# The first layer of a two-layer network worked half by half: where k, v, fc1 and the update of x run

**Trace summary.** The page is one execution under the profiler, slowest core; times in us unless marked ns, Lnnn a source line. Parts: engine busy times, 40 slices in busy tenths (PEclk is TensorE's granted clock), DMA queues, the critical chain, the costliest instruction groups (busy, mean ns, idle before and its releaser), DMA issues. The chain is left out here.

```text
span 2304.0 us, 40435 instructions
## 1 busy us (share of the span) xinstructions
PE 2197.2 (95%) x10494; PEld 1381.0 (60%) x10531; DVE 1829.4 (79%) x4804; ACT 1234.0 (54%) x1664; POOL 1385.3 (60%) x751
## 2 busy tenths in 40 slices
PE   7989998899999999999999999999999999989995
PEld 4656665456565565656556565655556564449884
DVE  7788886788888888888888888888888887765555
ACT  2232323466666566666656666666666664444442
POOL 2112120578787787878778787887878787643331
PEclk9999999999999999999999999999999999999997
DMA  7050202000000100000100000010000000311114
GB/s 241 22 197 1 85 8 96 21 19 14 16 13 16 35 16 14 13 18 17 34 13 13 21 14 16 13 34 17 14 16 13 20 9 8 148 46 48 46 45 135
DMA packets 90230, 91.25 MB, mean 40 GB/s; under 512 B 22212, under 2 KB 74948, under 8 KB 90120
## 3 DMA queue, kind: packets, MB, share of 16 engines
q1 hardware_dynamic: 85800, 81.35, 11.4%
q0 software_dynamic: 4352, 8.99, 1.2%
HBM read 57.37 MB, written 36.33 MB: 41 GB/s over the span
## 5 line engine op out<-in xcount | busy, mean ns | idle before, releaser
L1624 ACT ACTIVATE big<-P 128x1024 f32<-128x1024 f32 x512 | 512.1, 1020 | 109.2 <-PE P L1993 85.5
L2007 PE MATMUL P<-big,V 128*64 128x512 f32 x2048 | 468.8, 599 | 1.0 <-ACT big L1630 1.0
L649 POOL TENSOR_TENSOR spair<-spair,big 128x1024 f32<-128x1024 f32 x192 | 457.4, 2382 | 15.9 <-DVE hp L810 1.3
L649 POOL TENSOR_TENSOR opair<-opair,big 128x1024 f32<-128x1024 f32 x192 | 457.3, 2382 | 15.0
L1031 DVE CUSTOM_DVE_ANT_0 big<-P,near 128x512 f32<-128x512 f32 x512 | 348.8, 681 | 112.2 <-PE P L1977 108.4
L1977 PE MATMUL P<-kq 96*128 96x512 f32 x1008 | 415.5, 433 | 14.2 <-DVE kq L1015 11.1
L1992 PE MATMUL P<-kq 97*128 97x512 f32 x1024 | 411.4, 402 | 5.7 <-issue 2.8
L1034 DVE TENSOR_REDUCE mhalf<-P 128x1 f32<-128x512 f32 x512 | 349.2, 682 | 79.0 <-PE P L1977 68.5
L1993 PE MATMUL P<-kq 128*128 128x512 f32 x1024 | 408.9, 399 | 0.0
L1977 PEld LDWEIGHTS P<-kq 96*128 96x128 f32 x1008 | 181.8, 190 | 214.3 <-issue 114.0
L2007 PEld LDWEIGHTS P<-big,V 128*64 128x64 f32 x2048 | 135.2, 136 | 265.0 <-issue 262.7
(11 more groups left out here) (316 smaller groups left out, 3663.1 us busy)
## 6 DMA issues: line engine op xcount, KB each, us to landing
slots<-later SPq DMA_DIRECT2D x4, 4224.0 KB, 15.5
kq<-auxrows SPq DMA_DIRECT2D x64, 128.0 KB, 2.3
big<-in_wex SPq DMA_DIRECT2D x8, 768.0 KB, 11.4
xt<-slots SPq DMA_DIRECT2D x76, 66.0 KB, 1.8
near<-in_aux SPq DMA_DIRECT2D x64, 64.0 KB, 1.8
big<-yrows SPq DMA_DIRECT2D x8, 512.0 KB, 7.2
wqk_hi<-wparts SPq DMA_DIRECT2D x62, 64.0 KB, 1.8
wqk_lo<-wparts SPq DMA_DIRECT2D x62, 64.0 KB, 1.9
```

What stands on the lines that cost most here:

```text
L649: pool.tensor_tensor(psum8[s][:, :], psum8[s][:, :], pfull[:, j % RING, :], ALU.add).then_inc(S["p_added"], 1)
L1624: act.activation(pfull[:, j, :], banks(2 * (j % 2)), ACT.Exp, scale=DH1 ** -0.5).then_inc(S["exp_done"], 1)
L2007: mm = pe.matmul(P[64 * i:64 * i + 64, 4, :], V1[:, j, s, :], half(pfull[:, j, :], i), start=(j == 0), stop=(j == T - 1))
```

**Starting point.**

| | before |
|---|---|
| time, median of 3 runs | 2314.11 us (2312.39 to 2315.57) |
| the profiled execution's own time | 2305.89 us |
| its span | 2304.0 us |
| mean granted TensorE clock | 0.985 |
| PE busy | 2197.2 us (95%) |
| DVE busy | 1829.4 us (79%) |
| POOL busy | 1385.3 us (60%) |
| ACT busy | 1234.0 us (54%) |

**Computes.**

```python
# layer 0, for each batch; mod gives scale, shift and gate vectors from c
h = layernorm(x) * (1 + ca) + sa
a = layernorm(h) * norm1_g + norm1_b
q, k, v = a @ qkv_w.T                       # 16 heads of 8
q, k = elu(q) + 1, elu(k) + 1
kv, ksum = k.T @ v, k.sum(tokens)           # by head
attn = (q @ kv) / (q @ ksum + 1e-6)
x1 = h + attn @ proj_w.T + proj_b
a = layernorm(x1) * norm2_g + norm2_b
y = x1 + gelu(a @ fc1_w.T + fc1_b) @ fc2_w.T + fc2_b
x = x + ga * y                              # then a routed feed-forward (18 units of 64)
# layer 1: softmax attention with 16 heads over 1024 tokens, then routed experts
```

**Patch.** k and v of layer 0 are written to banks of their own (k to 2 and 3, v to 4 and 5), in the order k of half 0, v of half 0, k of half 1, v of half 1. The minimum, the exponential and the sum of k and of q go by halves. The copy of v out of PSUM moves from VectorE to ScalarE, also by halves. The two halves of `hT` change engines: half 0 is now ScalarE's, half 1 VectorE's. fc1 runs through all four chunks of half 0 and then all four of half 1, where before the halves alternated; fc2 of a half waits for that half's GELUs alone. The three steps of `x += ga * (x1 + fc2_b)` move from VectorE to GpSimd, right behind the inverse root of the second norm. There are fewer `keep_busy` matmuls in four places: 6 to 2, 6 to 2, 5 to 4 and 4 to 1.

```diff
@@ -157,7 +157,7 @@
 YD_AT = NHALF * B
 
 EACH = {"f_moments": 32, "f_eps": 8, "f_rstd": 8, "f_h": 24, "f_xn": 8, "rb_steps": 9 + 2 * T,
-        "k0_mm": T, "q0_mm": NHALF, "num_mm": T, "den_eps": NHALF, "den_inv": NHALF, "o0_tok": NHALF, "o0_turned": NHALF,
+        "k0_mm": 2 * NHALF, "q0_mm": NHALF, **{n: NHALF for n in ("k0_min", "k0_exp", "k0_done", "v0_copied", "q0_min", "q0_exp", "q0_done")}, "num_mm": T, "den_eps": NHALF, "den_inv": NHALF, "o0_tok": NHALF, "o0_turned": NHALF,
         "proj_mm": T, "x1_done": NHALF, "fc1_mm": FC * NHALF, "fc1_act": FC * NHALF, "fc2_mm": T, "xa_done": NHALF,
         "up_mm": CH0 * NHALF, "up_act": CH0 * NHALF, "bcb_mm": (CH0 - 1) * NHALF, "up_gated": (CH0 - 1) * NHALF,
         "downb_mm": CH0 * NHALF, "downb_end": NHALF, "xb_done": NHALF, "modulated": 2 * NHALF}
@@ -648,6 +648,16 @@
                         pool.wait_ge(S["p_added"], (T - 1) * n + j - 1 + ADD_AT)
                         pool.tensor_tensor(psum8[s][:, :], psum8[s][:, :], pfull[:, j % RING, :], ALU.add).then_inc(S["p_added"], 1)
 
+            def x1_to_x(b):
+
+                x1b, tens = tok(A[:, 7, :]), [128, T, D]
+                pool.wait_ge(S["x1_done"], EACH["x1_done"] * (b + 1))
+                pool.tensor_tensor(x1b, tok(A[:, 6, :]), over(biasb[:, 1, :], tens), ALU.add).then_inc(S["x1_bias"], 1)
+                pool.wait_ge(S["x1_bias"], b + 1)
+                pool.tensor_tensor(x1b, x1b, over(modg[:, b, 0, :], tens), ALU.mult).then_inc(S["x1_scaled"], 1)
+                pool.wait_ge(S["x1_scaled"], b + 1)
+                pool.tensor_tensor(tok(xs[:, b, :]), tok(xs[:, b, :]), x1b, ALU.add).then_inc(S["x_ready"], 1)
+
             pool.sem_inc(S["p_added"], ADD_AT)
             pool.sem_inc(S["sum_mm"], SUM_AT)
             pool.memset(v0x[:, :, D:D + 1], 1.0).then_inc(S["v0_ones"], 1)
@@ -660,6 +670,7 @@
                 if b > 0:
                     inverse_root(f"c0{b - 1}")
                 inverse_root(f"a2{b}")
+                x1_to_x(b)
                 if b > 0:
                     inverse_root(f"c1{b - 1}")
                 inverse_root(f"b0{b}")
@@ -817,8 +828,8 @@
                 dve.wait_ge(S[sem], EACH[sem] * b + i + 1)
 
             def hT_half(tag, bank, scale, bias):
-                dve.wait_ge(S["turned"], NHALF * TR_TAGS[tag] + 1)
-                dve.tensor_scalar(half(hT, 0), P[:, bank, :], scale, bias, ALU.mult, ALU.add).then_inc(S["hT_dve"], 1)
+                dve.wait_ge(S["turned"], NHALF * TR_TAGS[tag] + 2)
+                dve.tensor_scalar(half(hT, 1), P[:, bank + 1, :], scale, bias, ALU.mult, ALU.add).then_inc(S["hT_dve"], 1)
 
             def router(b, tag, n, k, bank, bank2, table, factor):
 
@@ -1120,20 +1131,38 @@
                     set_modT()
                 if b > 0:
                     c_residual(b - 1)
+
+                kpsum = tiles(2)
+                def k_min(i):
+                    ts = slice(i * TPH, (i + 1) * TPH)
+                    dve.wait_ge(S["k0_mm"], EACH["k0_mm"] * b + 2 * i + 1)
+                    dve.tensor_scalar(tok(A[:, 2, :])[:, ts, :], kpsum[:, ts, :], 0.0, None, ALU.min).then_inc(S["k0_min"], 1)
+
+                def k_done(i):
+                    ts = slice(i * TPH, (i + 1) * TPH)
+                    dve.wait_ge(S["k0_exp"], EACH["k0_exp"] * b + i + 1)
+                    dve.scalar_tensor_tensor(tok(A[:, 2, :])[:, ts, :], kpsum[:, ts, :], 0.0, tok(A[:, 3, :])[:, ts, :], ALU.max, ALU.add).then_inc(S["k0_done"], 1)
+
+                def q_min(i):
+                    dve.wait_ge(S["q0_mm"], EACH["q0_mm"] * b + i + 1)
+                    dve.tensor_scalar(half(A[:, 0, :], i), P[:, i, :], 0.0, None, ALU.min).then_inc(S["q0_min"], 1)
+
+                def q_done(i):
+                    dve.wait_ge(S["q0_exp"], EACH["q0_exp"] * b + i + 1)
+                    dve.scalar_tensor_tensor(half(A[:, 0, :], i), P[:, i, :], 0.0, half(A[:, 1, :], i), ALU.max, ALU.add).then_inc(S["q0_done"], 1)
+
+                k_min(0)
+                if b > 0:
                     c_moments(b - 1, 0)
-
-                kpsum = P[:, 2:6, :].rearrange("p a (t c) -> p (a t) c", c=2 * D)
-                dve.wait_ge(S["k0_mm"], EACH["k0_mm"] * (b + 1))
-                dve.tensor_scalar(tok(A[:, 2, :]), kpsum[:, :, 0:D], 0.0, None, ALU.min).then_inc(S["k0_min"], 1)
-                dve.tensor_copy(v0x[:, :, 0:D], kpsum[:, :, D:2 * D]).then_inc(S["v0_copied"], 1)
-                dve.wait_ge(S["k0_exp"], b + 1)
-                dve.scalar_tensor_tensor(tok(A[:, 2, :]), kpsum[:, :, 0:D], 0.0, tok(A[:, 3, :]), ALU.max, ALU.add).then_inc(S["k0_done"], 1)
-                dve.wait_ge(S["q0_mm"], EACH["q0_mm"] * (b + 1))
-                dve.tensor_scalar(A[:, 0, :], banks(0), 0.0, None, ALU.min).then_inc(S["q0_min"], 1)
+                k_min(1)
+                k_done(0)
+                k_done(1)
+                q_min(0)
+                q_min(1)
                 if b > 0:
                     half_stats(f"c0{b - 1}", 1, tok(xs[:, b - 1, :]))
-                dve.wait_ge(S["q0_exp"], b + 1)
-                dve.scalar_tensor_tensor(A[:, 0, :], banks(0), 0.0, A[:, 1, :], ALU.max, ALU.add).then_inc(S["q0_done"], 1)
+                q_done(0)
+                q_done(1)
 
                 dve.wait_ge(S["kv_mm"], b + 1)
                 dve.tensor_scalar(kvs[:, D:D + H0], by_head, P[:, 6, D:D + 1], None, ALU.mult).then_inc(S["ks_masked"], 1)
@@ -1170,13 +1199,6 @@
                     dve.wait_ge(S["wh_parts"], 2)
                     for i in range(2):
                         dve.tensor_tensor(wraw[:, i * N:(i + 1) * N], wraw[:, i * N:(i + 1) * N].bitcast(F32), whigh[:, i * N:(i + 1) * N].bitcast(F32), ALU.subtract).then_inc(S["wh_parts"], 1)
-                dve.tensor_tensor(tok(A[:, 7, :]), tok(A[:, 6, :]), over(biasb[:, 1, :], tens), ALU.add).then_inc(S["x1_bias"], 1)
-
-                dve.wait_ge(S["x1_bias"], b + 1)
-                dve.wait_ge(S["mod_in"], 1)
-                dve.tensor_tensor(tok(A[:, 7, :]), tok(A[:, 7, :]), over(modg[:, b, 0, :], tens), ALU.mult).then_inc(S["x1_scaled"], 1)
-                dve.wait_ge(S["x1_scaled"], b + 1)
-                dve.tensor_tensor(x[:, :, :], x[:, :, :], tok(A[:, 7, :]), ALU.add).then_inc(S["x_ready"], 1)
                 if b > 0:
                     c_norms(b - 1)
                 dve.wait_ge(S["x_ready"], b + 1)
@@ -1184,10 +1206,9 @@
                     dve.wait_ge(S["fc2_mm"], EACH["fc2_mm"] * b + (i + 1) * TPH)
                     residual(b, x, 4, x, i, "xa_done")
                     half_moments(f"b0{b}", i, x)
-
-
-                for i in range(NHALF):
-                    half_norm(f"b0{b}", i, x, xn)
+                    if i > 0:
+                        for r in range(NHALF):
+                            half_norm(f"b0{b}", r, x, xn)
                 hT_half(f"b0{b}", 2, modT[:, 4, b:b + 1], modT[:, 3, b:b + 1])
                 router(b, "rb", E0, K0, 5, 7, 0, 1.0)
                 if b == B - 1:
@@ -1573,8 +1594,8 @@
             act.wait_ge(G["weights_in"], W_EARLY)
 
             def hT_half(tag, bank, scale, bias):
-                act.wait_ge(S["turned"], NHALF * TR_TAGS[tag] + 2)
-                act.activation(half(hT, 1), P[:, bank + 1, :], ACT.Identity, bias=bias, scale=scale).then_inc(S["hT_act"], 1)
+                act.wait_ge(S["turned"], NHALF * TR_TAGS[tag] + 1)
+                act.activation(half(hT, 0), P[:, bank, :], ACT.Identity, bias=bias, scale=scale).then_inc(S["hT_act"], 1)
 
             def c_copies(b):
                 act.wait_ge(G["h_kept"], 16 * b + 16)
@@ -1673,10 +1694,17 @@
             act.sem_inc(S["o_norm"], NORM_AT)
             for b in range(B):
                 hT_half(f"a1{b}", 6, vecs[:, 0:1], vecs[:, 1:2])
-                act.wait_ge(S["k0_min"], b + 1)
-                act.activation(A[:, 3, :], A[:, 2, :], ACT.Exp).then_inc(S["k0_exp"], 1)
-                act.wait_ge(S["q0_min"], b + 1)
-                act.activation(A[:, 1, :], A[:, 0, :], ACT.Exp).then_inc(S["q0_exp"], 1)
+                for i in range(NHALF):
+                    act.wait_ge(S["k0_min"], EACH["k0_min"] * b + i + 1)
+                    act.activation(half(A[:, 3, :], i), half(A[:, 2, :], i), ACT.Exp).then_inc(S["k0_exp"], 1)
+                    act.wait_ge(S["k0_mm"], EACH["k0_mm"] * b + 2 * i + 2)
+                    if b == 0 and i == 0:
+                        act.wait_ge(S["v0_ones"], 1)
+                    ts = slice(i * TPH, (i + 1) * TPH)
+                    act.activation(v0x[:, ts, 0:D], tiles(4)[:, ts, :], ACT.Copy).then_inc(S["v0_copied"], 1)
+                for i in range(NHALF):
+                    act.wait_ge(S["q0_min"], EACH["q0_min"] * b + i + 1)
+                    act.activation(half(A[:, 1, :], i), half(A[:, 0, :], i), ACT.Exp).then_inc(S["q0_exp"], 1)
                 if b == 1:
                     act.wait_ge(G["wraw_in"], 64)
                     for i in range(2):
@@ -1685,7 +1713,7 @@
```

(36 more changed lines are left out.)

**Forecast.** Layer 0 was taken as a chain of hand-overs, about 92 us per batch, hidden by nothing of the next batch. Gains of 9 and 7.5 us sum to 16.5, cut to 14 for unseen hand-overs: 2300 us, range 2292 to 2311.

**Outcome.** New time over old: 1.0077, so slower.

The changed kernel takes 2332.47 us (median of 5 runs, 2326.79 to 2335.72) against 2314.11 us for the kernel before (median of 5 as well, 2312.39 to 2318.86): a ratio of 1.0077, with a 95% interval of 1.0057 to 1.0097. It is slower, by about 18 us, where 14 us less was forecast.

The account below looks back on a forecast made before the run.

Parts of the forecast that it names:

- k, v and q by halves: Layer 0's first stage, k to q's last sum: about 2 us less in batches 1 to 3, 3 in batch 0, sum 9.
- GpSimd's first operation: Second norm in layer 0: first of three long GpSimd operations starts with half 1's norm and costs it about 2 us.
- The row that the price came from: Profile row cited for VectorE's norms: eight tiles took 2.35 us alone, 3.29 us beside one GpSimd operation of 1.26 us.
- the strongest one to the other side: Three GpSimd operations block half 1's norm in turn, clock dips longer: some 4 us a batch back, 2318 us; slower: 0.05.
- fc1's half 0: Second stage, layer 0: fc1's half 0 covers most of the about 2 us that GpSimd costs half 1's norm.
- Fewer zeros: Part of the opposing case: with fewer matmuls of zeros TensorE's clock dips longer than before; whole case 2318 us.
- fc1 and fc2: Second stage, hT to fc2 in layer 0: 3 us gained in batch 0, 1.5 us in the others, 7.5 in all.

**Why the prediction was wrong: the update on GpSimd, not the halves.**

**Main cause.** 14 us less were forecast and 18 us more measured. The three steps of x's update on GpSimd, put right behind the inverse root of the second norm, run at the same time as half 1's four norm operations on VectorE and hold them up. The eight operations of that norm take 8.68 us in place of 2.35 us, in a place where TensorE waits for each of them. This part alone in the kernel before made it 1.28% slower (2347.41 against 2317.53 us). Taking it out of the changed kernel made that 0.40% faster than the kernel before (2307.52 us). Layer 0's end moves by 27.9 us in the first case and by 25.6 us in the second, so the two agree on the part's cost: some 6 to 7 us a batch.

**k, v and q by halves were to give 2 us in each of batches 1 to 3 and 3 us in batch 0.** Right in kind, and near in the sum. In batch 2 the stretch from the first transposes to q's last sum fell from 12.88 to 10.48 us, 2.4 us. In batch 0 the gain was smaller than forecast: from the first transposes to the residual behind the projection 19.20 us in place of 20.08, 0.9 us. That makes 8.1 us over the four batches, where 9 were forecast. The copy of v and the wait for k and v left VectorE's timeline.

**GpSimd's first operation was to cost half 1's norm about 2 us.** This is the step that failed, and it failed on the count. The price of one, 2 us, was right: 2.11 us each. The forecast let only the first of three operations collide and supposed that the norm would then be through. In the trace just one norm operation gets through after a GpSimd operation, then the next GpSimd operation holds the next one, and so all three collide: 6.33 us. The row that the price came from could not show this, since there GpSimd had only one such operation. The forecast did name this way, that all three block the norm, as the strongest one to the other side, at some 4 us a batch and 2318 us; it gave slower a chance of 0.05, and priced it some 14 us too low.

The Trainium skill, page "SBUF — State Buffer", section "Who interferes with whom", says that VectorE and GpSimd share a pair of SBUF ports as an exclusive lock, that `tensor_scalar` can enter the modes which take it, and that whoever issues second blocks until the first has finished. By that rule each GpSimd operation of 2.34 us can cost the norm up to 2.34 us, and 3 x 2.34 = 7.0 us is an estimate of the bound. The traces agree with that bound: 6.33 us. That it is these ports was not tested on its own, as no run put the operands elsewhere. But `hT`'s copy and layer 0's residuals on VectorE read PSUM and kept their length beside GpSimd operations: in batch 2 of the changed kernel the two residuals from 213.91 on took 1.41 us, 0.69 us each as elsewhere, beside GpSimd's scaling of 2.65 us (212.35 to 215.00).

**fc1's half 0 was to cover most of that.** Also wrong. In TensorE's order all eight transposes of the norm stood ahead of fc1, so half 0 of `hT` lay ready from 235.90 to 243.03 in batch 2 and was not used. With half 1's transposes put behind fc1's half 0 the norm still took 8.69 us, but the kernel took 2317.54 us, level with the kernel before (ratio 1.0011). So this change of TensorE's order is worth most of the 18 us, with the collision left as it is.

**Fewer zeros were to make the clock dip longer, in the case held to be unlikely.** The clock does dip more: the mean went from 0.985 to 0.976, and fc1 in batch 2 began at 0.50 and took 9.81 us, against 8.80 us in the kernel before, where it dipped too, and 7.65 us at the full clock with the update back on VectorE. Over the four batches fc1 took 5.6 us more than before (38.5 against 33.0 us). But the count of zeros is not the reason. With all of them put back the kernel took 2334.78 us (ratio 1.0085) and the clock still fell to 0.50. TensorE had only transposes to do in that stretch: in the 4 us from 234.00 it was busy 1.41 us and the granted clock was 0.94, in the next 5 us it was busy 1.40 us and the clock was 0.50. With fc1's half 0 put into that wait it stayed at 0.98 to 1.00 there; it then fell to 0.50 only behind the wait, and fc1's second half took 5.40 us in batch 2 in place of 3.9. So the dip is a second price of the same wait, 1.6 to 2.3 us a batch against the full clock, and part of it was there before the change.

**fc1 and fc2 were to give 3 us in batch 0 and 1.5 us in each of the others, 7.5 us in all.** Right in kind, too large in size. It shows where nothing collides, with the update back on VectorE. From the first residual behind the projection to the second residual behind fc2 the gain was then 2.0 us in batch 0 (21.87 against 23.86 us), 1.7 us in batch 2 (23.52 against 25.19 us) and 1.7 us in batch 3; in batch 1, where VectorE has other work of 2.35 us in the stretch, it lost 0.5 us. That is 4.9 us in all, with VectorE the limit in batches 1 to 3. Together with the first stage layer 0's last residual started at 388.6 us against 401.2, so without the update on GpSimd the change is worth 12.6 us of layer 0 in one pair of profiles and 10.0 us in the timed runs (2307.52 against 2317.53 us), where the forecast of the whole was 14.

**What the end of the span adds.** Layer 0's end moved by 13 us in one pair of profiles, and the timed runs of the changed kernel and the kernel before differ by 18 us (13 to 22 by the interval). The two profiles differ by 26.5 us, since the profiled run of the kernel before was quick in a place that the change doesn't touch: while layer 1's expert weights are loaded. The wait before the first routing step of batch 1 there (timeline of VectorE) was in the kernel before

```profile
1993.35 0.22 DVE L1272 TENSOR_REDUCE rmax<-P 128x8 f32<-128x64 f32 x1 [2.03 <-PE P L2281]
```

and in the kernel after

```profile
2014.75 0.23 DVE L1293 TENSOR_REDUCE rmax<-P 128x8 f32<-128x64 f32 x1 [6.21 <-remote]
```

From layer 1's last `scores` matmul to the last expert's copy the profile before took 351.9 us. The profiles of the changed kernel and of the variants with the update on VectorE, with the update behind the norm, with the zeros back and with fc1's half 0 moved up took 365.4 to 365.5 us, both faster and slower kernels than the one before; the update alone took 361.8 us. So the gap of that stage has nothing to do with the order of the kernels' times. The profiled run of the kernel before was also the quickest of all that were timed of it. The wait shown makes up 4.2 of the 13.6 us between 351.9 and 365.5. What the waits marked "remote" stand for was not tried, and whether some of the 18 us lies there stays open; the interval allows both none and several.

**What to carry to other kernels.**

Before work is moved to GpSimd, list what VectorE runs beside it: here each GpSimd operation of a row held up one `tensor_scalar` from SBUF to SBUF, so price all of a row of GpSimd operations and not the first. A VectorE `tensor_tensor` with both inputs in SBUF was held up as well (5.64 us in place of 2.35). Place such a row beside work that reads PSUM or that nobody waits for. And when halves are meant to cover one another, read the consumer's own order: cover exists only if the ready half's work stands ahead of the wait for the other half.

**What the runs showed of the hardware.**

Short VectorE operations in a row did not hold up the long GpSimd operations beside them. GpSimd's three operations of 2.34 us followed one another at 2.42 us, though VectorE had norm operations of 0.34 us waiting the whole time; VectorE got through one in each gap. GpSimd's own operations took 2.34 us there, as they did beside the layer 1 norm, and 2.35 us with nothing of VectorE beside them (batch 0 of the kernel with the update behind the norm, from 48.79 on), so all of the loss was VectorE's.

Long VectorE operations do hold GpSimd up in return. With the update behind the norm, two `tensor_tensor` operations of VectorE with both inputs in SBUF ran in batch 1 beside GpSimd's second and third operation: they took 5.64 us in place of 2.35, and GpSimd's took 3.21 us each in place of 2.34.

The inverse root (`pow` on 4 elements of each partition, 1.03 us on GpSimd) ran beside half 0's norm operations and held none of them up. In the kernel before, batch 2 (timeline of POOL, and the view of the norm's line):

```profile
228.75 1.03 POOL L630 TENSOR_TENSOR rstd<-veps,halfneg 128x4 f32<-128x4 f32 x1 [1.11 <-DVE veps L803]
```

```profile
L810 DVE TENSOR_SCALAR xn<-big,mv,rstd x8: 340/340/346, 228.6 to 230.6; 128x128 f32<-128x128 f32 x8
```

None of the eight took longer than 0.346 us.
